# Attention: the causal mask by a GpSimd select on the exponentials instead of mask matmuls

### What does this kernel compute?

```python
q, k, v = (qkv[:, :, 0], qkv[:, :, 1], qkv[:, :, 2])
logits = jnp.einsum('bqhd,bkhd->bhqk', q, k)
causal_mask = jnp.triu(jnp.ones((s, s), bool), 1)
logits = jnp.where(causal_mask, -jnp.inf, logits) * scale
att = jax.nn.softmax(logits, axis=-1)
out = jnp.einsum('bhqk,bkhd->bqhd', att, v).reshape(b, s, d)
return out @ out_w + out_b
```

### Which lines change?

GpSimd zeroes the upper triangle of the exponentials in `probs` after ScalarE has written them. The mask matmuls into `ps_s` go; those into `ps_m` stay. The product with V of a chunk's last group waits for the selects of that chunk.

```diff
--- before.py
+++ after.py
@@ -480,6 +480,7 @@
         m_lo = sem("m_lo")
         s_ps = sem("s_ps")
         p_ready = sem("p_ready")
+        p_causal = sem("p_causal")
         pv_done = sem("pv_done")
         o_copied = sem("o_copied")
         fin_ps = sem("fin_ps")
@@ -555,11 +556,27 @@
                     b, h = batch_head(n)
                     pool.tensor_copy(v_st[u][:, :, 0:HD], g.v[:, ds(b * (SEQ // P), SEQ // P), ds(h * HD, HD)])\
                         .then_inc(v_in, 1)
+
+                keep_all = pool.to_reg(0.0)
+
+                def keep_causal(n):
+                    for t, (c, kt, q0) in enumerate(TILES_OF):
+                        diag = kt - c * TPC
+                        if diag >= 0:
+                            w = P * (1 + diag % 2)
+                            tri = probs[:, t % (2 * TPC), q0:q0 + w]
+                            pool.wait_ge(p_ready, n * NT + t + 1 + START)
+                            on_its_own(pool, g)
+                            pool.affine_select(tri, tri, [[1, w]], ALU.is_ge, keep_all, base=P - w,
+                                               channel_multiplier=-1).then_inc(p_causal, 1)
                 stage_v(0, 0, 0)
                 stage_v(1, 1, 0)
                 with pool.Fori(0, TRIPLES) as i:
                     for v in range(3):
                         stage_v(3 * i + v + 2, (v + 2) % 3, 3 * i + v)
+                        keep_causal(3 * i + v)
+                keep_causal(HEADS - 2)
+                keep_causal(HEADS - 1)
 
             @block.vector
             def _(dve):
@@ -699,20 +716,18 @@
 
                 def scores(n, u, t):
                     c, kt, q0 = TILES_OF[t]
-                    out, diag = ps_s[:, (u + t) % 3], kt - c * TPC
+                    out = ps_s[:, (u + t) % 3]
                     pe.wait_ge(mrow_in[c], n * 32 + 32 + START)
                     pe.wait_ge(p_ready, upto(n, NT, t - 2) + START)
                     mm = pe.matmul(out[:, q0:], k_st[u][:, kt * P:(kt + 1) * P], q_st[u][:, c * CT + q0:(c + 1) * CT],
-                                   start=True, stop=diag < 0)
-                    if diag >= 0:
-                        w = P * (1 + diag % 2)
-                        mm = pe.matmul(out[:, q0:q0 + w], g.ident_bf[:, :], g.mask_bf[:, 3 * P - w:3 * P],
-                                       start=False, stop=True)
+                                   start=True, stop=True)
                     mm.then_inc(s_ps, 1)
 
                 def times_v(n, u, q):
 
                     pe.wait_ge(p_ready, n * NT + (q + 1) * TPC + START)
+                    if q in CHUNK_END:
+                        pe.wait_ge(p_causal, n * 4 * TPC + (TILES_OF[q * TPC][0] + 1) * TPC + START)
                     if TILES_OF[q * TPC][1] == 0:
                         pe.wait_ge(o_copied, n * 4 + TILES_OF[q * TPC][0] + START)
                     for t in range(q * TPC, (q + 1) * TPC):
```

### Where does the old version spend its time?

How to read it: one execution, slowest core, us unless ns; L and a number is a source line. 1 busy time by engine, 2 the same in 40 slices (tenths; PEclk the granted TensorE clock), 3 DMA queues, 4 the chain that set the end, 5 groups by cost and what they waited for, 6 DMA issues and landing times. The chain is left out here.

```text
span 3156.6 us, 54122 instructions
## 1 busy us (share of the span) xinstructions
PE 2785.0 (88%) x15972; PEld 1990.6 (63%) x15972; DVE 1795.0 (57%) x3247; ACT 1409.4 (45%) x2732; POOL 463.9 (15%) x411
## 2 busy tenths in 40 slices
PE   6699999999999999857854786899999999999980
PEld 5455555555555555446743565688888888888870
DVE  5566666666666666357764646433454555555443
ACT  3255666666566666524431101322354444445430
POOL 0100000000000000037664262610000000000007
PEclk9789999999999999968876995899999999999995
DMA  4411121111111111010002004301133223323315
GB/s 166 138 22 22 21 31 21 21 21 21 21 27 25 21 21 21 6 54 13 13 6 27 0 0 190 114 33 50 38 113 138 101 100 120 130 100 110 129 45 152
DMA packets 95401, 189.82 MB, mean 60 GB/s; under 512 B 10760, under 2 KB 67960, under 8 KB 92048
## 3 DMA queue, kind: packets, MB, share of 16 engines
q1 hardware_dynamic: 72608, 155.31, 17.6%
q0 software_dynamic: 6144, 16.79, 1.7%
q10 hardware_dynamic: 16496, 16.26, 1.5%
HBM read 123.78 MB, written 53.48 MB: 56 GB/s over the span
## 5 line engine op out<-in xcount | busy, mean ns | idle before, releaser
L581 DVE TENSOR_REDUCE maxes<-ps_m 128x1 f32<-128x512 f32 (+3 forms) x1280 | 733.1, 602 | 385.2 <-PE ps_m L688 197.0
L645 ACT ACTIVATE probs<-ps_s 128x512 f32<-128x512 f32 (+1 forms) x1280 | 644.7, 549 | 448.8 <-PE ps_s L705 218.4
L705 PE MATMUL ps_s<-q_stack,k_stack 128*128 128x512 f32 (+1 forms) x1280 | 550.9, 434 | 5.1 <-ACT probs L645 4.9
L685 PE MATMUL ps_m<-k_stack,q_stack 96*128 96x512 f32 (+3 forms) x1280 | 514.4, 406 | 25.6 <-DMA k_stack<-q_k_hi 25.1
L705 PEld LDWEIGHTS ps_s<-q_stack,k_stack 128*128 128x128 f32 x1280 | 246.2, 193 | 296.2 <-ACT probs L645 254.9
L1940 ACT ACTIVATE moe_silu<-ex_ps_g 42x512 f32<-42x512 f32 (+1 forms) x248 | 147.9, 596 | 441.0 <-PE ex_ps_u L136 323.3
L721 PE MATMUL ps_o<-probs,v_stack 128*32 128x512 f32 (+1 forms) x2560 | 339.4, 562 | 0.5 <-ACT probs L645 0.5
L1893 DVE TENSOR_TENSOR moe_h<-moe_silu,ex_ps_u 128x512 f32<-128x512 f32 x217 | 149.2, 688 | 280.8 <-ACT moe_silu L1940 280.8
L134 PE MATMUL ex_ps_y<-moe_dnh,moe_hh 42*128 42x256 f32 x992 | 305.6, 308 | 0.1
L685 PEld LDWEIGHTS ps_m<-k_stack,q_stack 96*128 96x128 f32 x1280 | 253.8, 198 | 50.0 <-issue 25.3
L135 PE MATMUL ex_ps_y<-moe_dnl,moe_hh 42*128 42x256 f32 x992 | 279.8, 282 | 0.0
(11 more groups left out here) (241 smaller groups left out, 4807.2 us busy)
## 6 DMA issues: line engine op xcount, KB each, us to landing
moe_up<-in_w_up SPq DMA_DIRECT2D x24, 1898.0 KB, 7.4
moe_dn<-in_w_down SPq DMA_DIRECT2D x24, 896.0 KB
slots_in<-moe_zero SPq DMA_DIRECT2D x23, 512.0 KB, 5.0
moe_rows<-slots_in SPq DMA_DIRECT2D x23, 512.0 KB, 8.2
slots_out<-moe_y ACTq DMA_DIRECT2D x23, 512.0 KB, 4.4
q_k_hi<-qkh SPq DMA_DIRECT2D x8, 1024.0 KB, 4.2
q_k_lo<-qkl SPq DMA_DIRECT2D x8, 1024.0 KB, 6.5
q_stack<-q_k_hi SPq DMA_DIRECT2D x64, 128.0 KB
```

Source lines behind the costliest of these rows:

```text
L581: dve.reduce_max(maxes[:, i, c:c + 1], ps_m[:, (u + x) % 3, 0:w], AX.X).then_inc(max_used, PER_MAX)
L645: act.activation(probs[:, t % (2 * TPC), q0:], ps_s[:, (u + t) % 3, q0:], ACT.Exp, scale=SCALE)\
L685: mm = pe.matmul(ps_m[:, (u + x) % 3, 0:w], q_st[u][0:MROW, i * P:(i + 1) * P], k_st[u][0:MROW, c * CT:c * CT + w], start=True, stop=not d ...
L705: mm = pe.matmul(out[:, q0:], k_st[u][:, kt * P:(kt + 1) * P], q_st[u][:, c * CT + q0:(c + 1) * CT], start=True, stop=diag < 0)
```

### How fast was the old version?

| | |
|---|---|
| time, median of 3 runs | 3157.74 us (3155.63 to 3158.11) |
| span of the profiled execution | 3156.6 us |
| TensorE busy, whole span | 2785.0 us (88%) |
| VectorE, ScalarE, GpSimd busy, whole span | 1795.0, 1409.4, 463.9 us |
| TensorE busy, 500 to 700 us (attention) | 199.02 of 200 us, granted clock 1.00 |
| VectorE, ScalarE, GpSimd busy, 500 to 700 us | 131.80, 123.52, 2.41 us |

### Faster or slower?

New time over old: 0.9827, so faster.

The changed kernel takes 3101.44 us (median of 4 runs, 3100.6 to 3105.8) against 3157.64 us before (4 runs, 3155.63 to 3158.11): ratio 0.9827, 95% interval 0.9813 to 0.9841, 56.2 us or 1.8% faster. The span of the profiled execution fell from 3156.6 to 3099.2 us.

What follows compares the result with a forecast made beforehand. The prediction took TensorE to bound the attention stage, busy 199.02 of 200 us. From 3157.7 us it took off 77 us for masks and added 20 us for waits: 3101 us, range 3070 to 3152 us.

Steps and rivals of the forecast that it cites:

- 77 us gained: TensorE's stream in the attention stage: 512 mask matmuls removed at a mean of 0.15 us each, all on the path.
- 20 us lost: First chunk of each head: TensorE waits 0.4 to 1.3 us for GpSimd's selects, 13 to 42 us in all, 20 taken.
- the pair of intervals read as the price: Score matmul starts around a maximum: 0.55 us apart with the mask, 0.34 us without, so a mask costs 0.21 us.
- the forecast's bound from below: TensorE's stream, where wider neighbours hide some of a mask's cost: at least the mask's weight load alone, 96 ns.
- the copy's rate: First chunk on GpSimd: at 0.40 us for 256 elements, four selects take some 1.5 us.
- 1.1 us of room: First chunk: from the end of GpSimd's copy of V to the product with V, about 1.1 us without the mask between.
- the two-input rate: First chunk on GpSimd: at 723 ns for 256 elements, four selects take some 2.4 us.
- The way to the slower side: Selects of 1 us each on GpSimd cost 125 us over 32 heads, ending about 3206 us; chance of slower 0.12.

Runs made afterwards that it cites:

- the run with unused masks: The changed kernel, selects kept, plus 512 matmuls of the mask shapes at their old place, written to the maxima's PSUM tile before its own matmul overwrites it: 3187.94 us.

### Why the prediction came out right, and which terms were off

**The main cause.** The kernel is faster because 512 mask matmuls left the stream of the engine that sets the pace, and each had taken about 0.12 us of it. With masks and selects both gone the kernel took 3097.68 us (0.9813 of before); an ordinary head, one without a turn of TensorE's loop of three heads, fell from 36.38 to 34.43 us there, 1.95 us for 16 masks. With the mask matmuls kept in the kernel before, at their place, but written where no exponential waits for them, an ordinary head took 36.38 us as before, so that it is TensorE's time and not an earlier signal to ScalarE. (That kernel took 3185.44 us, 30.3 us more than the one before, as TensorE stood still for over 2 us at each of its loop's nine turns; this cost is outside the ordinary heads.) TensorE was busy for 199.02 us of 200 before, and 198.13 after.

**Right: what bounds the stage, and that the selects fit on GpSimd.** TensorE's stream sets the time, and the first chunk is the only one whose selects hold it up: between the kernel with and without selects the other intervals of a head agree within 0.02 us. The forecast of 3101 us met 3101.44 us, and that closeness is luck: its two terms, 77 us gained and 20 us lost, were each some 15 us too large, and their errors cancelled. A third, 3.7 us lost at the turns of the loop, stood in no term.

**The gain was sized too high: 0.15 us a mask, 77 us.** The step that failed is the pair of intervals read as the price, 0.55 us with the mask and 0.34 us without. Both had a maximum of 128 columns with its own mask between, but before the first score matmul, at 717.31, stood another mask of the maxima, and before the other, at 721.34, a plain maximum. After the change the same place as the first takes 0.42 us (723.98 to 724.40), so the price was 0.13 us and not 0.21. Places that do match, a head's last group, before and after (timeline of TensorE's matmuls; start us, us, line, tiles, shapes):

```profile
713.85 0.48 PE L705 MATMUL ps_s<-q_stack,k_stack 128*128 128x512 f32 x1
714.17 0.23 PE L709 MATMUL ps_s<-mask_bf,ident_bf 128*128 128x128 bf16 x1
714.21 0.48 PE L685 MATMUL ps_m<-k_stack,q_stack 96*128 96x512 f32 x1
714.53 0.39 PE L705 MATMUL ps_s<-q_stack,k_stack 128*128 128x512 f32 x1
714.76 0.28 PE L709 MATMUL ps_s<-mask_bf,ident_bf 128*128 128x256 bf16 x1
714.80 0.48 PE L685 MATMUL ps_m<-k_stack,q_stack 96*128 96x512 f32 x1
715.12 0.28 PE L705 MATMUL ps_s<-q_stack,k_stack 128*128 128x256 f32 x1
...
715.68 1.07 PE L721 MATMUL ps_o<-probs,v_stack 128*32 128x512 f32 x8
```

```profile
721.01 0.48 PE L722 MATMUL ps_s<-q_stack,k_stack 128*128 128x512 f32 x1
721.33 0.40 PE L702 MATMUL ps_m<-k_stack,q_stack 96*128 96x512 f32 x1
721.57 0.40 PE L722 MATMUL ps_s<-q_stack,k_stack 128*128 128x512 f32 x1
721.81 0.39 PE L702 MATMUL ps_m<-k_stack,q_stack 96*128 96x512 f32 x1
722.04 0.28 PE L722 MATMUL ps_s<-q_stack,k_stack 128*128 128x256 f32 x1
...
722.48 1.07 PE L736 MATMUL ps_o<-probs,v_stack 128*32 128x512 f32 x8
```

The score matmuls of the group (L705 before, L722 after) are 0.68, 0.59 and 0.56 us apart, to the product with V, where masks stand, and 0.56, 0.47 and 0.44 us without: 0.12 us each, whether the mask has 128 or 256 columns. The same rows show where the 0.12 us lie. The matmul behind a mask starts 0.04 us after it, behind 256 columns (714.76 to 714.80) as behind 128 (714.17 to 714.21). The other 0.08 us stand in that next matmul: the maximum of 512 columns is followed after 0.32 us where a mask stands before it (714.21 to 714.53) and after 0.24 us where none does (721.33 to 721.57). This is also what misled the forecast's pair: in the trace before, the score matmul at 717.31, behind a mask of the maxima, was followed after 0.32 us, the one at 721.34, behind a plain maximum, after 0.23 us, and these 0.09 us were booked to the mask. With all masks at 128 columns the time was 3155.29 us against 3155.38. What in the next matmul takes the 0.08 us, its weight load that has only the short mask to hide behind or the change between fp32 and bf16, was not isolated; the forecast's bound from below, the mask's own weight load of 96 ns, lies near the price but is not shown to be its cause.

**Some of the gain is given back where the loop turns.** An ordinary head gained 1.82 us, one with the turn 1.49 us. ScalarE restarts late there, whatever TensorE does: over nine turns it is idle for 2.32 to 2.53 us before and 2.32 to 2.60 us after. Before, then after (ScalarE's exponentials, and the score matmul that waits for them):

```profile
756.54 1.64 ACT L645 ACTIVATE probs<-ps_s 128x512 f32<-128x512 f32 x4 [2.52 <-issue]
...
757.19 0.38 PE L705 MATMUL ps_s<-q_stack,k_stack 128*128 128x256 f32 x1 [0.60 <-ACT probs L645]
```

```profile
726.88 1.64 ACT L662 ACTIVATE probs<-ps_s 128x512 f32<-128x512 f32 x4 [2.60 <-PE ps_o L736]
...
727.53 0.38 PE L722 MATMUL ps_s<-q_stack,k_stack 128*128 128x256 f32 x1 [1.01 <-ACT probs L662]
```

ScalarE is idle for 2.52 us before and 2.60 us after, and TensorE, which now gets there earlier, waits 1.01 us where it waited 0.60. The product with V that the second row names is not what ScalarE waits for: in the trace after, ScalarE's queue records nothing from its loop's branch at 723.97 us to 726.69 us, and in the trace before nothing from the branch at 753.70 to 756.34 us. In both gaps two packets come in on DMA queue 14, one of the two for instructions; that ScalarE waits for its code is inferred from this, and no run tried it. In the kernel without masks and selects an ordinary head gained 1.95 us and one with the turn 1.54 us. Nine turns with 0.41 us less gain make 3.7 us. With the copy of V put behind the selects this stayed.

**The loss was sized too high: 20 us.** It was taken from four selects at the copy's rate, said to be 1.5 us, against 1.1 us of room. The room was right. The 1.5 us were not what that rate gives: 0.40 us for 256 elements makes 1.2 us for the four selects' 128, 256, 128 and 256, and 1.24 us is what they took from start to end: 293 and 400 ns each, 1.39 us together, less what they run into one another. (At the two-input rate the elements give 2.2 us, not 2.4.) Worked out so, the forecast's own rows give a wait of 0.1 us a head and 3 us in all. What was left is a wait of about 0.13 us in an ordinary head: with the copy put behind the selects the interval from the product with V of a head's last group to the next head's first fell from 3.24 or 3.16 to 3.06 us, and the kernel to 3097.49 us, 0.9814 of before (0.9827 with the copy in front). The place was right, the size was 3 us and not 20. GpSimd's copies after, for the heads' times:

```profile
692.39 0.40 POOL L557 COPY v_stack<-v 128x256 f32 x1 [2.14 <-PE ps_o L736]
...
726.99 0.40 POOL L557 COPY v_stack<-v 128x256 f32 x1 [2.14 <-PE ps_o L736]
...
797.43 0.40 POOL L557 COPY v_stack<-v 128x256 f32 x1 [2.15 <-PE ps_o L736]
```

34.60 us from 692.39 to 726.99 for an ordinary head that took 36.38 us before; the two heads from 726.99 to 797.43, one with the turn and one without, take 70.44 us.

**The way to the slower side did not happen.** Selects of 1 us each were to hold the first chunk for 2.9 us and end at 3206 us. The chip took 0.29 and 0.40 us. The Trainium skill, GPSIMD Engine Reference, section Engine selection, has GpSimd at roughly line rate for one input and about twice as slow as VectorE for two. The traces agree as far as they go: 400 ns for a select of 256 elements after, 723 ns for the two-input operation of the same size in the profile before, both on GpSimd; no row compares it with VectorE.

**The sum that the runs give:** 512 masks at 0.122 us, 62.5 us, less 3.7 us at the loop's turns and 3 us behind the copy, 55.8 us; 56.2 us were measured.

### What carries over to other kernels?

On an engine that is busy all the time, a small matmul is priced by how much later the next one starts, and both readings must come from the same place in the pattern; its columns may cost nothing. It can cost more in the matmul behind it than in itself. Work that moved to an idle engine cost here only what it queued behind: look for the place where that engine has another duty just then, and put the duty last. After any change to the pacing engine's loop, look at the turn of the loop by itself, since a kernel can lose there alone what it gained in every head.

### What did the runs show of the hardware that was not expected?

**TensorE's code in a loop.** In the kernel before, a DMA queue for instructions (number 8 in the profile, the only one that differs) moves 26 packets in the whole run and none from 297 to 1300 us, through nine turns of a loop of 988 queue instructions and 684 matmuls. In both kernels with moved masks it moves 107 packets, 73 or 74 of them from 320 to 1250 us, some nine a turn, at 16.4 KB each (1.20 MB over 73), and TensorE stands still for 2.3 to 2.8 us (from one matmul's start to the next) shortly after each turn; the kernels took 30.3 and 32.6 us more than the one before. One of the two has as many recorded instructions per turn as the kernel before; that its first head, ahead of the loop, is longer and so shifts the loop's code is a guess that was not tried. That the queue is TensorE's is inferred from its appearing together with these stalls.

The Trainium skill, Runtime: NRT & Kernel Launch, section Instruction fetch mechanics, gives TensorE 128 KiB for instructions, refilled in blocks of 16 KiB, and warns of branches to code that is no longer there. The packets' size agrees. The section's remark that only two blocks are kept, which it works out from the 32 KiB of other engines, does not agree with the kernel before if queue 8 is TensorE's, since its loop runs for some 1000 us without a packet.

**What a stall of TensorE costs beyond itself.** The stall of about 2 us in the run with unused masks was followed by some 6 us at the granted clock of 0.50, 1.2 GHz, in the turn shown (about half as long in six of the nine turns), and the head was 3.67 us longer than before on average, of which the idle time of the one that was looked at closely, 2.25 us, is some 60%. The 1.33 to 1.6 us from one matmul's start to the next at the turns of the changed kernel left the clock at 1.00, and so did the first turn of the run with the masks moved in the kernel before, where 2.48 us passed from one matmul's start to the next.
